# Expert tiles of a top-1 layer: gathered rows through a scratch tensor and turned by VectorE, and one weight gather per tile

**Profiler page.** The page is one execution under the profiler, slowest core; times in us unless marked ns, Lnnn a source line. Parts: engine busy times, 40 slices in busy tenths (PEclk is TensorE's granted clock), DMA queues, the critical chain, the costliest instruction groups (busy, mean ns, idle before and its releaser), DMA issues.

```text
span 1356.8 us, 24530 instructions; the slowest of 8 cores (1352.3 to 1356.9 us)
## 1 busy us (share of the span) xinstructions
PE 1322.0 (97%) x8612; PEld 819.1 (60%) x8750; DVE 879.6 (65%) x1378; ACT 572.7 (42%) x767; POOL 437.2 (32%) x395
## 2 busy tenths in 40 slices
PE   6999999999999999999999999999999999999997
PEld 2455444467666666666666666666666666666653
DVE  3798688767787887878878643645454444545363
ACT  4666243434443444444443243434343343434342
POOL 1011000002543545435452424333432433333431
PEclk9999999999999999999999999999999999999999
DMA  9998668852487767677562244474646465663546
GB/s 213 282 258 182 165 194 222 250 186 79 109 158 169 136 138 169 122 183 127 140 142 36 74 75 100 98 146 80 138 73 139 79 141 86 124 133 63 79 66 129
DMA packets 59051, 185.99 MB, mean 137 GB/s; under 512 B 15569, under 2 KB 15953, under 8 KB 56338
## 3 DMA queue, kind: packets, MB, share of 16 engines
q0 software_dynamic: 28768, 86.29, 39.0%
q1 hardware_dynamic: 25984, 83.40, 18.8%
q10 hardware_dynamic: 4178, 14.72, 3.1%
HBM read 202.70 MB, written 87.29 MB: 214 GB/s over the span
## 4 chain that ended last, share of the span: by engine, by line
PE 91%; DMA 3%; DVE 2%; issue 1%; ACT 1%; DVEq 1%; ACTq 0%; POOL 0%; SPq 0%; POOLq 0%
PE pS L1260 30%; PE pO L1277 30%; PE pE L1328 9%; PE pO L1241 5%; PE pO L1159 4%; PE pS L1241 3%; PE pS L1159 2%; PE pO L1217 2%; PE pO L1260 1%; PE pE L1320 1%; DMA Wv<-wvT 1%; DMA xin<-x 1%; DMA fin<-out 1%; PE pS L1217 1%; PE pE L1150 1%
## 5 line engine op out<-in xcount | busy, mean ns | idle before, releaser
L1277 PE MATMUL pO<-V,ring 128*128 128x512 bf16 x1917 | 462.0, 379 | 8.3 <-ACT stag L1096 2.5
L1260 PE MATMUL pS<-Qb,xnT 128*128 128x256 bf16 x3840 | 458.3, 273 | 0.2 <-DVE run L701 0.2
L1260 PEld LDWEIGHTS pS<-Qb,xnT 128*128 128x128 bf16 x3840 | 374.9, 98 | 90.5 <-issue 0.4
L701 DVE TENSOR_TENSOR run<-run,pS 128x512 f32<-128x512 f32 x225 | 154.7, 688 | 321.8 <-ACT ring L1115 314.3
L1115 ACT COPY ring<-pS 128x512 f32<-128x512 f32 x240 | 140.4, 585 | 461.7 <-PE pS L1260 430.6
L1277 PEld LDWEIGHTS pO<-V,ring 128*128 128x128 bf16 x2016 | 195.6, 98 | 198.9 <-issue 6.5
L623 DVE SCALAR_TENSOR_TENSOR dump<-px,nmean,G 128x1024 uint8<-128x1024 f32 x192 | 252.6, 1316 | 26.0 <-DMA px<-x 6.4
L775 DVE TENSOR_TENSOR ring<-ring,pM 128x1024 f32<-128x1024 f32 x128 | 155.3, 1215 | 2.5 <-issue 2.4
L515 POOL DMA_INDIRECT We<-s_W,widx x78 | 86.2, 1105 | 214.4 <-PE pE L1328 144.3
L1127 ACT ACTIVATE ring<-ring,cst_s 128x1024 bf16<-128x1024 f32 x128 | 147.5, 1153 | 2.7 <-DVE ring L775 2.7
L1328 PE MATMUL pE<-We,xgT 128*128 128x512 bf16 x604 | 143.1, 379 | 1.1
(11 more groups left out here) (159 smaller groups left out, 1001.5 us busy)
## 6 DMA issues: line engine op xcount, KB each, us to landing
px<-x SPq DMA_DIRECT2D x64, 512.0 KB, 5.6
xin<-x SPq DMA_DIRECT2D x32, 512.0 KB, 6.5
s_W<-ewp POOLq DMA_DIRECT2D x32, 512.0 KB, 8.8
out<-px SPq DMA_DIRECT2D x32, 512.0 KB, 6.8
out<-stag POOLq DMA_DIRECT2D x30, 512.0 KB, 7.1
s_xnb<-xnb SPq DMA_DIRECT2D x32, 256.0 KB, 5.5
s_Q<-Qst ACTq DMA_DIRECT2D x14, 512.0 KB, 7.3
Qb<-s_Q ACTq DMA_DIRECT2D x14, 512.0 KB, 4.0
```

The lines of the kernel that those rows point to most:

```text
L701: v.tensor_tensor(rn, rn, ps, op=Alu.max).then_inc(v_max, 1)
L1260: mm = t.matmul(out, xnT4[:, 2 * k + kt, dc, :], rows[:, dc, :], start=(dc == 0), stop=(dc == 7))
L1277: mm = t.matmul(pO[q][:, h * 512:(h + 1) * 512], ptile(c, kt, q), V3[:, 2 * k + kt, h * 512:(h + 1) * 512], start=(k + kt == 0), stop=(k = ...
```

**Old kernel.**

| what | value |
|---|---|
| time, median of 3 runs | 1358.14 us (1357.93 to 1358.61) |
| profiled execution | 1358.46 us, its span 1356.8 us on the slowest core |
| spans of the 8 cores | 1352.3 to 1356.9 us, granted clock 0.998 to 1.000 |
| PE / DVE / ACT / POOL busy | 97% / 65% / 42% / 32% |
| idle PE after 690 us, by its waits | 2.5 us for L1096, 1.3 us for L704 |
| expert matmuls (L1328) | 624, first at 783 us, last at 1332 us |
| turns of gathered rows on PE (L1320) | 312 transposes, 39 tiles |
| copy of the turned rows (L1071) | ScalarE, 1.01 us a tile |
| VectorE from 840 to 1320 us | busy for 27 to 31 of each 60 us |
| PE work for the ninth block's maximum and sums | L1359 0.41 us, L1307 0.50 us, L1370 0.41 us |

**Task.**

```python
xn = layernorm(x)                                   # x: (8, 4096, 1024) float32
Q, K, V = xn @ Wq.T + bq, xn @ Wk.T + bk, xn @ Wv.T + bv
attn = softmax(Q @ K.T * 1024 ** -0.5) @ V
chosen = argmax(xn @ gate_w.T, -1)                  # 8 experts, one for each row
ffn = xn + expert_w[chosen] @ xn                    # expert_w: (8, 1024, 1024)
out = x + attn + ffn
```

**Change tried.** TensorE's turn and ScalarE's copy go. SyncE stores each gathered tile to a scratch tensor `s_xg` and loads it back as four pieces, in which partition 32q + t holds columns 256q to 256q + 255 of row 32k + t; VectorE turns each piece in 32 by 32 blocks into `xgT`. The weights are laid out so that row pairs of `s_W` are one row of 16 KB, and one gather fetches both halves, once both halves of the tile before are done. The gather of rows is issued two tiles ahead. `MB` goes from 9 to 8, so the ninth block's maximum and sums are VectorE's.

```diff
-MB = 9
+MB = 8
+    s_xg = nc.dram_tensor("s_xg", [NX, 128, D], BF16, kind="Internal").ap()
...
+            for n in range(NX):                        # SyncE
+                sy.wait_ge(ld_xg, 16 * (n + 1))
+                sy.dma_start(s_xg[n], xg[:]).then_inc(st_xg, 16)
+                sy.wait_ge(st_xg, 16 * (n + 1))
+                if n == 0:
+                    sy.wait_ge(v_perm, 2)
+                if n >= 1:
+                    sy.wait_ge(v_xT, n)
+                for k in range(4):
+                    sy.dma_start(xq[k][:], s_xg[n, 32 * k:32 * k + 32, :].rearrange(
+                        "t (q f) -> q t f", q=4)).then_inc(ld_xq, 16)
...
-            def gather_w(n, h):                        # GpSimd
+            def gather_w(n):
                 if n >= 1:
-                    g.wait_ge(t_H, 2 * (n - 1) + h + 1)
+                    g.wait_ge(t_H, 2 * n)
                 g.indirect_dma_start(
-                    We[:, h * 4096:(h + 1) * 4096], None,
-                    s_W, bass.IndirectOffsetOnAxis(widx[:, 2 * n + h:2 * n + h + 1], 0),
+                    We[:], None, w_pairs,
+                    bass.IndirectOffsetOnAxis(widx[:, n:n + 1], 0),
                     bounds_check=w_rows, oob_is_err=False
-                ).then_inc(ld_w[h], 16)
+                ).then_inc(ld_w, 16)
             def gather_x(n):
                 if n >= 1:
-                    g.wait_ge(t_xT, n)
+                    g.wait_ge(st_xg, 16 * n)
...
-                    if h in T_AT and T_AT[h] + 1 < NX:
-                        gather_x(T_AT[h] + 1)
-                    if h in H0_AT and H0_AT[h] + 1 < NX:
-                        gather_w(H0_AT[h] + 1, 0)
+                    if T_AT.get(h) == 0:
+                        gather_x(1)
+                    if h in H0_AT and H0_AT[h] + 2 < NX:
+                        gather_x(H0_AT[h] + 2)
                     if h in H1_AT and H1_AT[h] + 1 < NX:
-                        gather_w(H1_AT[h] + 1, 1)
+                        gather_w(H1_AT[h] + 1)
...
+            def turn_x(n):                             # VectorE, at the start of its step
+                v.wait_ge(ld_xq, 64 * (n + 1))
+                if n >= 1:
+                    v.wait_ge(t_H, 2 * n)
+                for k in range(4):
+                    op = v.transpose(xT4[:, k], xq[k][:].rearrange("p (c i) -> p c i", c=8))
+                op.then_inc(v_xT, 1)
...
-            def turn_xg(n):                            # TensorE
-                t.wait_ge(ld_xg, 16 * (n + 1))
-                t.wait_ge(a_y, 2 * n) if n else t.wait_ge(v_perm, 1)
-                for dc in range(8):
-                    tr = t.transpose(pEb[:, dc * 128:(dc + 1) * 128],
-                                     xg[:, dc * 128:(dc + 1) * 128], identb[:])
-                tr.then_inc(t_xT, 1)
             def expert(n, h):
-                t.wait_ge(ld_w[h], 16 * (n + 1))
-                t.wait_ge(a_xT, n + 1) if h == 0 else t.wait_ge(a_y, 2 * n + 1)
+                t.wait_ge(ld_w, 16 * (n + 1))
+                if h == 0:
+                    t.wait_ge(v_xT, n + 1)
+                    if n >= 1:
+                        t.wait_ge(a_y, 2 * n)
+                else:
+                    t.wait_ge(a_y, 2 * n + 1)
```

More of the change, by code:

```diff
@@ L173, in build_nc @@
     perm = at("perm", [128, 39], U32, SB + 2048)
-    widx = at("widx", [128, 78], U32, SB + 2208)
+    widx = at("widx", [128, 39], U32, SB + 2208)
     cst = at("cst_s", [128, 8], F32, SB + 2560)
@@ L182, in build_nc @@
     M4 = at("M4", [128, 8], F32, SB + 2784)
-    X4 = at("X4", [128, 32], F32, SB + 2912)
+    X4 = at("X4", [128, 32], F32, SB + 512)
+    xq = [at(f"xq{k}", [128, 256], BF16, o) for k, o in enumerate(
+        (SB, SB + 1280, SB + 2912, SB + 3424))]
     cqL = at("cqL", [32, 128], F32, SB + 768)
@@ L305, in build_nc @@
         v_perm = sem("v_perm")
-        ld_w = [sem(f"ld_w{h}") for h in range(2)]
+        ld_w = sem("ld_w")
         ld_xg = sem("ld_xg")
-        t_xT = sem("t_xT")
-        a_xT = sem("a_xT")
+        st_xg = sem("st_xg")
+        ld_xq = sem("ld_xq")
+        v_xT = sem("v_xT")
         t_H = sem("t_H")
@@ L508, in add_out @@
                             accum_op=Alu.add).then_inc(st_out, 16)
-            w_rows = g.to_reg(E * 256 - 1)
-            def gather_w(n, h):
+            w_rows = g.to_reg(E * 128 - 1)
+            w_pairs = s_W.rearrange("(r h) f -> r (h f)", h=2)
+            def gather_w(n):
                 if n >= 1:
-                    g.wait_ge(t_H, 2 * (n - 1) + h + 1)
+                    g.wait_ge(t_H, 2 * n)
                 g.indirect_dma_start(
-                    We[:, h * 4096:(h + 1) * 4096], None,
-                    s_W, bass.IndirectOffsetOnAxis(widx[:, 2 * n + h:2 * n + h + 1], 0),
+                    We[:], None, w_pairs,
+                    bass.IndirectOffsetOnAxis(widx[:, n:n + 1], 0),
                     bounds_check=w_rows, oob_is_err=False
-                ).then_inc(ld_w[h], 16)
+                ).then_inc(ld_w, 16)
             def gather_x(n):
                 if n >= 1:
-                    g.wait_ge(t_xT, n)
+                    g.wait_ge(st_xg, 16 * n)
                 g.indirect_dma_start(
@@ L566, in _ @@
                     g.wait_ge(cw, 16 * 32)
-                    gather_w(0, 0)
-                    gather_w(0, 1)
+                    gather_w(0)
                     base_stored(NT - 1)
@@ L754, in row_sums @@
             def row_sums(b):
-                if b <= 8 or b == NB:
-                    v.wait_ge(t_l, min(b, 9))
+                if b < MB or b == NB:
+                    v.wait_ge(t_l, min(b, MB))
                     v.reciprocal(linv[:], pM[:, 0:2]).then_inc(v_l, 1)
                     return
-                v.wait_ge(v_accf, b - BD)
+                v.wait_ge(v_accf, b - BD) if b > BD else v.wait_ge(p_fold, BD)
                 across(acc[:, 0:256], Alu.add)
@@ L887, in route @@
                     v.drain()
-                    w3 = widx[:].rearrange("p (t h) -> p t h", h=2)
-                    v.tensor_scalar(w3[:, :, 0], et, P2, None, op0=Alu.add)
-                    v.tensor_scalar(w3[:, :, 1], et, P2, 1.0, op0=Alu.add, op1=Alu.add)
+                    v.tensor_scalar(widx[:], et, 0.5, PID, op0=Alu.mult, op1=Alu.add)
                     v.drain()
                     v.sem_inc(v_perm, 1)
+            xT4 = xgT[:].rearrange("p (c g t) -> p g c t", c=8, g=4)
+            def turn_x(n):
[5 more added lines that the diff above has]
+                op.then_inc(v_xT, 1)
             def psum(G):
@@ L899, in psum @@
                 if G % 8 == 0:
-                    v.wait_ge(t_l if G <= 64 else v_l, G // 8)
+                    v.wait_ge(v_l, G // 8)
                     v.tensor_tensor(acc[:], P0, P1, op=Alu.add).then_inc(v_sum, 1)
@@ L912, in _ @@
             for c in range(-LEAD, LAST + 1):
+                for h in (2 * c, 2 * c + 1):
+                    if h in T_AT:
+                        turn_x(T_AT[h])
                 if c % 16 == 14 and 0 <= c < NP:
@@ L1065, in _ @@
                                     ).then_inc(st_Q[gq % 2], 16)
[L1067 to L1071, removed]
             def evict_y(n, h):
@@ L1080, in evict_job @@
             def evict_job(h):
-                if h in T_AT:
-                    evict_x(T_AT[h])
                 if h in H0_AT:
@@ L1333, in job @@
             def job(h):
-                if h in T_AT:
-                    turn_xg(T_AT[h])
                 if h in H0_AT:
@@ L1411, in _host_inputs @@
     tri[:, 128:256] = 1.0
-    ewp = ew.reshape(E, 2, 512, 8, 128).transpose(0, 4, 1, 3, 2).reshape(E * 256, 4096)
+    ewp = ew.reshape(E, 2, 512, 4, 8, 32).transpose(0, 3, 5, 1, 4, 2).reshape(E * 256, 4096)
     return {
```

**Effect.** The kernel now needs 3.6% more time.

| | before | changed |
|---|---|---|
| time, median | 1358.18 us (1357.93 to 1358.61, 4 runs) | 1407.1 us (1403.73 to 1409.61, 4 runs) |
| ratio, 95% interval | 1 | 1.0358 (1.0341 to 1.0374) |
| slowest core's span | 1356.8 us | 1404.9 us |
| granted clock of the 8 cores | 0.998 to 1.000 | 0.981 to 0.990 |

The change costs 49 us.

The account below looks back on a forecast made before the run. TensorE was taken to bound the kernel, never idle from 840 to 1260 us. The sum was 1358.1 - 18.8 (work leaving TensorE) + 23 (waits for weights) = 1362 us, range 1342 to 1379 us.

Parts of the forecast that it names:

- The direction (slower, at 0.53): Whole kernel: slower by over 0.2% at 0.53, within 0.2% at 0.09, faster by over 0.2% at 0.38.
- What leaves TensorE: TensorE's queue: eight transposes a tile, 0.45 us over 39 tiles, 17.6 us, plus ninth block about 1.2 us; together 18.8 us.
- The ninth block's share: TensorE's queue: the ninth block's transposes and sums leave it, worth about 1.2 us by their lengths.
- The waits for weights: TensorE at seven changes of expert: 2 MB requested late, with 7.0 or 8.7 us room; 2.5 to 4.5 us each, 23 us.
- a wait costs what it lasts: TensorE, never idle from 840 to 1260 us: whatever it waits for is added to the time.
- the trip through scratch ... should also hide: Gathered rows' store and loads: issued a tile ahead, so hidden, with nothing added to the sum.
- VectorE's own time, counted as nothing: VectorE, about half busy, takes the turns, each due a whole step before its product; 0 us counted.
- The other way out: Weight gather: 16 KB rows at 400 GB/s arrive within about 7.5 us, waits under 1 us each, giving 1344 us.

**Why the prediction was wrong.**

The prediction was 1362 us with a range of 1342 to 1379 us; 1407.1 us was measured, against 1358.2 us before. The main cause of the loss is the one gather of 2 MB of weights: asked for only when the tile before is quite done, it comes too late for a single weight buffer. With the two early gathers of halves put back, and the new path of the rows kept, the kernel took 1364.3 us, 43 of the 49 us less. The direction (slower, at 0.53) and this cause were foreseen. The forecast sum had 23 us for the waits on weights, where 33.3 us were measured; it had nothing for the low clock behind the waits (16.7 us) and nothing for the trip of the rows through scratch (16.0 us of waits).

The slowest core's span adds up, in us from the trace: 1356.9 before, -18.8 for the work taken from TensorE, +30.6 for seven waits at changes of expert, +2.7 for one wait on a gather that moves no weights, +16.0 for four waits for the turned rows, +16.7 for matmuls slowed behind the waits. That is 1404.1, against 1404.9 measured.

- **What leaves TensorE, 18.8 us.** Borne out. With the rows turned by VectorE but not taken through the scratch tensor (so that the products are of other data), and the weights fetched as before, the kernel took 1346.5 us; its span falls short of the full 18.8 us by 6.0 us, and its trace shows 6.3 us of waits and slowed matmuls. The ninth block's share was put at about 1.2 us by lengths that add up to 1.32 us, which changes nothing.
- **The waits for weights, put at 2.5 to 4.5 us each and 23 us in all.** The mechanism was right and the size too low: seven waits of 4.4 us on the mean. The gather was taken to need 10.5 us from the start of GpSimd's issue (1.0 us of issue and 9.5 us alone), against 7.0 us of room. Up to the matmuls that waited it took 11.0 us on the mean, with a scatter of results, a gather of rows and the trip's loads beside it, and in the instance at 1007 us GpSimd issued it 0.9 us after the half that it waited for. The eighth wait, 2.7 us at 824 us, was for a gather with all its rows out of bounds, issued only at 818.5 us because GpSimd stood behind other transfers.
- **The step that failed: a wait costs what it lasts.** The sum had no term for TensorE's granted clock, which was 1.00 from 690 to 1320 us before. Behind a wait of 4.63 us the trace of the changed kernel has it at 0.50 (1.2 GHz in place of 2.4 GHz), and the eight expert matmuls behind it took 3.57 us in place of 1.89 us. Eight waits were followed by such slowed matmuls, seven of 3.8 us or more and one of 2.8 us, in some cases with part of the next group slow as well. Together that is 16.7 us, nearly as much as the whole gain. It is the same with the late gather alone in the old kernel: 1393.7 us, of which 25.1 us are waits for weights and 12.8 us the slowed matmuls behind them. The Trainium skill tells of this under "TensorE: Matmul & The Clock Gate", section "HAM oscillation — how this bites in real kernels": waits for DMA between bursts of matmuls bring the engine back to its low clock, and the next burst starts cold. The trace agrees, with 0.50 granted at 1008 to 1010 us.
- **The second step that failed: "the trip through scratch ... should also hide".** It was counted as issued a tile ahead, with no latency worked out. The first tile has no tile ahead of it: its store was issued at 771.0 us and its loads at 783.1 us, beside the first 2 MB of weights, and TensorE waited 10.5 us. Later store, wait and loads in series on single buffers can take longer than a tile (19.2 us in one instance of the kernel with the early gathers, where a tile comes round every 14 us or so), and near the end, where steps have no scores, tiles come round sooner still. With the trip left out of that kernel the ratio to the kernel before was 0.9907, with it 1.0045: the trip, with the earlier gather of rows that goes with it, costs 19 us and takes all of TensorE's gain. Starting the expert jobs three steps later took the first wait away and brought others late in the kernel, 1.0014.
- **The trip's company.** The first tile's store of 256 KB, started by SyncE, took some 12 us beside the 2 MB of weights that GpSimd had asked for; the next one, without weights beside it, some 3 us. The Trainium skill says under "DMA: Bandwidth & Descriptors", section "Issuing engines are not separate DMA queues", that transfers started by different engines run on the same 16 DMA engines and interleave. The trace agrees with it, by these 12 and 3 us.
- **VectorE's own time, counted as nothing.** Too low by some 6 us. The turns take 1.4 us a tile, and where the trip is left out TensorE still waits 4.7 us for VectorE and loses 1.6 us to slowed matmuls: one turn stood behind VectorE's work on a block's maximum.
- **The other way out, one gather of 16 KB rows at 400 GB/s with waits under 1 us.** It did not come. Row size was not the reason: with two gathers of 8 KB rows asked for as late, and both waited for, the kernel took 1424.5 us, ratio 1.0447 (1.0396 to 1.0497), no better than one gather of 16 KB rows at 1.0358, and the weights took 11.1 us from the first issue, as against 11.0 us. With two late gathers of which the first half of the product needs only one, it took 1390.8 us.

Partly settled: how much of each late gather's time is its own transfer. In the old kernel with the late gather alone, where there is no trip beside it, it took 10.5 us on the mean in place of 11.0 us. No run took away the scatter of results.

**What to carry to other kernels.**

When two fetches into halves of a single buffer are made one, the fetch starts when the last half is free and is needed when the first is read; work out that room from the timeline, and set it against the measured time of the whole fetch (here 7 us against 11 us). On a kernel whose TensorE never idles, count behind each wait of 4 to 5 us another 1 to 3 us at half clock, as here. A detour through memory is hidden only if its whole series (store, landing, load, landing) fits the period of a tile on the buffers it has, also for the first tile and where steps are shortest.

**What the runs showed of the hardware that was not expected.**

- In the changed kernel the waits of 3.8 to 5.4 us were all followed by slowed matmuls, costing 1.4 to 2.8 us each. Shorter ones went either way: one of 2.99 us there was followed by eight matmuls in 1.89 us, one of 2.62 us in the kernel without the trip by eight in 3.52 us.
- A gather in which no weights move still cost TensorE 2.7 us once, by being late. GpSimd had waited 7.0 and 3.8 us for other transfers before it issued the gather at 818.5 us, and TensorE went on at 824.2 us. With two late gathers of halves, both waited for, one such wait was 5.1 us.
- Two gathers of 8 KB rows back to back, both waited for, brought no earlier start than one of 16 KB rows: 11.1 us from the first issue against 11.0 us, and at the seven changes of expert 34.4 us of waits against 30.6 us, with a longest of 7.3 us against 5.4 us.
